# Spreading the bf16 terms of two head groups on two row halves in turns

**Profiler page.** The page is one execution under the profiler, slowest core; times in us unless marked ns, Lnnn a source line. Parts: engine busy times, 40 slices in busy tenths (PEclk is TensorE's granted clock), DMA queues, the critical chain, the costliest instruction groups (busy, mean ns, idle before and its releaser), DMA issues.

```text
span 333.7 us, 7626 instructions; the slowest of 8 cores (331.7 to 333.7 us)
## 1 busy us (share of the span) xinstructions
PE 311.6 (93%) x2686; PEld 202.7 (61%) x2686; DVE 257.6 (77%) x516; ACT 237.7 (71%) x510; POOL 67.4 (20%) x113
## 2 busy tenths in 40 slices
PE   8969998999999999999999999999998899998696
PEld 8837433354766877643444656776667666566596
DVE  4798999988892777899979875349629899897753
ACT  2736877779459766878878647755972698988765
POOL 9168110000000000000000000000000466666320
PEclk9998999999999999999999999999999999999779
DMA  6980000000000000000000000000000000000000
GB/s 131 232 279 0 2 4 2 2 0 2 0 4 2 0 0 2 2 0 3 2 3 2 0 2 0 3 0 2 0 2 1 2 0 3 0 2 3 1 2 18
DMA packets 3252, 5.95 MB, mean 18 GB/s; under 512 B 784, under 2 KB 1936, under 8 KB 3216
## 3 DMA queue, kind: packets, MB, share of 16 engines
q1 hardware_dynamic: 3216, 5.46, 6.1%
HBM read 5.33 MB, written 0.13 MB: 16 GB/s over the span
## 4 chain that ended last, share of the span: by engine, by line
PE 70%; DVE 21%; ACT 4%; issue 4%; POOL 0%; ACTq 0%; DVEq 0%; POOLq 0%
PE banks L1333 11%; PE banks L1224 7%; PE banks L1295 6%; PE banks L1138 6%; PE banks L1317 6%; DVE neg_max L1722 5%; PE banks L1232 5%; PE banks L1211 4%; PE banks L1264 4%; PE banks L1284 4%; PE banks L1161 3%; PE banks L1170 2%; PE banks L1177 2%; PE banks L1358 2%; DVE L0s_terms L1736 2%
## 5 line engine op out<-in xcount | busy, mean ns | idle before, releaser
L1492 ACT ACTIVATE probs<-banks 128x512 f32<-128x512 f32 x128 | 70.3, 595 | 15.5 <-PE banks L1317 14.2
L1722 DVE TENSOR_REDUCE neg_max<-banks 128x2 f32<-128x1024 f32 x64 | 75.7, 1217 | 6.4 <-PE banks L1284 6.1
L1138 PE MATMUL banks<-mean_weights 128*128 128x128 f32 x270 | 45.8, 304 | 1.2 <-POOL complement L1045 1.2
L1091 POOL TENSOR_TENSOR hidden<-hidden,out_sums 128x256 f32<-128x256 f32 x10 | 7.3, 735 | 190.5 <-ACT out_sums L1505 190.5
L1138 PEld LDWEIGHTS banks<-mean_weights 128*128 128x128 f32 x270 | 39.5, 212 | 8.3 <-issue 5.5
L1333 PE MATMUL banks<-probs,v_ones 128*32 128x256 f32 x512 | 39.6, 390 | 0.1
L1533 ACT ACTIVATE probs<-banks,neg_max_scaled,quant_scalars 128x512 f32<-128x512 f32 x32 | 24.6, 776 | 6.2 <-POOL neg_max_scaled L1106 6.2
L1224 PE MATMUL banks<-identity,cross_scores 128*77 128x128 f32 x144 | 25.4, 281 | 0.1
L1295 PE MATMUL banks<-parts,term_rows 128*128 128x256 bf16 x192 | 25.4, 283 | 0.0
L1224 PEld LDWEIGHTS banks<-identity,cross_scores 128*77 128x77 f32 x144 | 17.7, 147 | 8.6 <-issue 3.8
L1113 POOL TENSOR_SCALAR probs<-probs,prob_reciprocals 128x512 f32<-128x512 f32 x32 | 21.7, 692 | 5.5 <-DVE prob_reciprocals L1827 4.8
(11 more groups left out here) (170 smaller groups left out, 626.2 us busy)
## 6 DMA issues: line engine op xcount, KB each, us to landing
weights<-weights_in SPq DMA_DIRECT2D x3, 512.0 KB, 10.5
weights<-weights_in SPq DMA_DIRECT2D x3, 256.0 KB, 9.7
weights<-weights_in SPq DMA_DIRECT2D x1, 704.0 KB, 7.8
weights<-weights_in SPq DMA_DIRECT2D x1, 448.0 KB, 10.3
weights<-weights_in SPq DMA_DIRECT2D x2, 192.0 KB, 7.6
term_rows<-term_rows_in SPq DMA_DIRECT2D x4, 96.0 KB, 3.6
weights<-weights_in SPq DMA_DIRECT2D x1, 320.0 KB, 10.9
x<-x_t SPq DMA_DIRECT2D x2, 128.0 KB, 2.5
```

Of the source, the lines that this page charges most:

```text
L1138: nc.tensor.matmul(banks[:, place, 0:128], mean_w[:, :], mean_w[:, :], start=True, stop=True)
L1492: nc.scalar.activation(P[:, p.place["probs", (a, s, g, kt)], SEQ * e:SEQ * e + SEQ], bank(("score_t", args)), ACT.Exp, scale=SCALE[a]).the ...
L1722: nc.vector.tensor_reduce(nmax[:, ATTENTIONS.index(a), s, u, h:h + PAIR], banks[:, place:place + PAIR, :], AX.X, ALU.max, negate=True).the ...
```

**Timings so far.**

| what | value |
|---|---|
| time, median of 3 runs | 336.79 us (335.98 to 364.01) |
| the profiled execution's own time | 335.59 us |
| its span, slowest core | 333.7 us |
| spans of the 8 cores | 331.7 to 333.7 us |
| busy TensorE / VectorE / ScalarE / GpSimd | 311.6 / 257.6 / 237.7 / 67.4 us |
| chain that ended last: TensorE / VectorE / ScalarE / issue | 70% / 21% / 4% / 4% |
| the spread products' share of that chain | 6.5% |
| granted TensorE clock, mean of the slowest core | 0.985 |

**Reference program.**

```python
q = x @ Wq
k, v = jnp.split(ctx @ Wkv, 2, axis=-1)
scores = jnp.einsum('bid,bjd->bij', q, k) * SCALE     # layer 1 has biases too
probs = jax.nn.softmax(scores, axis=2)
return jnp.einsum('bij,bjd->bid', probs, v)
```

**Change tried.** Two groups of four heads are spread by one step: group 2n from rows 0 to 63 and group 2n+1 from rows 64 to 127, product after product in turns, into two neighbouring banks. For this the columns of q and k are put in another order on the host, so that the two groups lie in different row halves, and the 0/1 matrices hold two groups instead of four (half the memory to clear, the same four loads, all of which are now waited for). The banks are the pairs (2, 3) and (4, 5). The table of priorities is replaced; the number of products and of ScalarE moves stays.

```diff
@@ -117,16 +117,15 @@
 SECOND_BANKS = (2, 3)
 LAST_BANKS = (2, 3, 4)
...
-
-
-RINGS = {"dense": DENSE_BANKS, "first": DENSE_BANKS + SECOND_BANKS + PV_BANKS, "spread": SECOND_BANKS + PV_BANKS, "late": DENSE_BANKS + SECOND_BANKS,
+SPREAD_BANKS = (2, 4)
+
+
+RINGS = {"dense": DENSE_BANKS, "first": DENSE_BANKS + SECOND_BANKS + PV_BANKS, "spread pairs": SPREAD_BANKS, "late": DENSE_BANKS + SECOND_BANKS,
          "pairs": PAIR_BANKS, "second": SECOND_BANKS, "last": LAST_BANKS, "pv0": PV_BANKS[:1], "pv1": PV_BANKS[1:]}
 
 
 def dense(kind, name):
 
-    if kind == "spread":
-        return "spread"
     if name in ("L0n1", "L0s") and kind in ("center", "variance", "to_q", "to_k", "to_v") or kind in ("context_k", "context_v"):
         return "first"
     return "late" if name in LATE else "dense"
@@ -183,133 +182,135 @@
...
-LEAD = {('load', 2): -38.5, ('load', 3): 4.6, ('load', 4): -38.7, ('load', 5): 61.4, ('load', 7): 11.8,
...
+LEAD = {('load', 2): -86.1, ('load', 3): -52.8, ('load', 4): 144.3, ('load', 5): -86.9, ('load', 6): 44.5,
...
-SWITCH = {"x_score": "half", "int_score": "rows", "score": "half", "score_t": "half", "times_v": "quarter", "int_times_v": "quarter", "cross_times_v": "quarter"}
+SWITCH = {"spread": "half", "x_score": "half", "int_score": "rows", "score": "half", "score_t": "half", "times_v": "quarter", "int_times_v": "quarter", "cross_times_v": "quarter"}
...
@@ -441,10 +442,12 @@
                     masks = [add("vector", "mask_q", a, s, j, after=[y]) for j in range(GROUP)]
         if exact:
             spread = {}
-            for g in range(GROUPS):
+            y = None
+            for n in range(GROUPS // HALVES):
                 for w in "kq":
-                    y = add("tensor", "spread", a, s, w, g, after=[*parts[w], *spread.values()])
-                    spread[w, s, g] = add("scalar", f"spread_{w}", a, s, g, after=[y])
+                    y = add("tensor", "spread", a, s, w, n, after=[*parts[w], y])
+                    for g in range(HALVES * n, HALVES * n + HALVES):
+                        spread[w, s, g] = add("scalar", f"spread_{w}", a, s, g, after=[y])
             stacked = spread
         elif own and "q" in sides:
             stacked = [masks, *stacked[1:]]
@@ -643,7 +646,7 @@
     if kind == "center_vectors":
         return "first", key, ("vectors_centred", key)
     if kind == "spread":
-        return dense(kind, args[0]), key, (f"spread_{args[2]}", (args[0], args[1], args[3]))
+        return "spread pairs", key, tuple((f"spread_{args[2]}", (*args[:2], HALVES * args[3] + b)) for b in range(HALVES))
     if kind == "turn_max":
         return dense(kind, args[0]), key, ("q_max", key)
     if kind == "score":
@@ -718,7 +721,7 @@
 
     def in_ring(ring):
 
-        if ring != "pairs":
+        if not ring.endswith("pairs"):
             return {b: free[b] for b in RINGS[ring]}
         return {b: None if None in (free[b], free[b + 1]) else max(free[b], free[b + 1]) for b in RINGS[ring]}
 
@@ -784,14 +787,14 @@
                 ring, key, empty = product
                 name = (kind, key) if not ring.startswith("pv") else ("pv_bank", key)
                 place = first_free(in_ring(ring))[1]
-                taken = (place, place + 1) if ring == "pairs" else (place,)
+                taken = (place, place + 1) if ring.endswith("pairs") else (place,)
 
                 since, spare = first_free({b: free[b] for b in DENSE_BANKS + SECOND_BANKS}) or (t, place)
                 gap = min(gap, t - since)
                 p.spare[name] = spare, emptied.get(spare)
                 p.place[name], p.place_before[name] = place, [emptied[b] for b in taken if b in emptied]
...
-                    read = empty[i] if kind == "int_score" else empty
+                    read = empty[i] if kind in ("int_score", "spread") else empty
                     holder.setdefault(read, []).append(b)
                     emptied[b], free[b] = read, None
...
-        select = sb("term_rows", [128, GROUPS, 2, PARTS, PAIR, 128], mybir.dt.uint16)
+        select = sb("term_rows", [128, HALVES, 2, PARTS, PAIR, 128], mybir.dt.uint16)
...
                 sp.wait_ge(*at("select_cleared", ()))
-                for g in range(GROUPS):
-                    r = slice(32 * g, 32 * g + 32)
-                    sp.dma_start(select[r, g, :, :, :, :], select_in[r, :, :, :, :]).then_inc(*mark(f"select_load{g}", (), 16))
+                for b in range(GROUPS):
+                    r = slice(32 * b, 32 * b + 32)
+                    sp.dma_start(select[r, b % HALVES, :, :, :, :], select_in[r, :, :, :, :]).then_inc(*mark(f"select_load{b}", (), 16))
...
@@ -1285,17 +1288,20 @@
                                                  start=True, stop=True)
                         i.then_inc(*mark("scored", args))
                     elif kind == "spread":
-                        a, s, w, g = args
+                        a, s, w, n = args
                         emptied((kind, args))
-                        pe.wait_ge(*at(f"select_load{g}", ()))
+                        for b in range(GROUPS):
+                            pe.wait_ge(*at(f"select_load{b}", ()))
                         for part, name in enumerate(("hi", "mid", "lo")):
                             pe.wait_ge(*at(f"{w}_{name}", (a, s)))
                         for b in range(PAIR):
                             for part in range(PARTS):
-                                i = nc.tensor.matmul(bank((kind, args))[:, S * b:S * b + S],
-                                                     select[:, g, "qk".index(w), part, b, :].bitcast(BF16),
-                                                     parts[:, s, part if w == "q" else 5 - part, :],
-                                                     start=part == 0, stop=part == PARTS - 1)
+                                for c in range(HALVES):
+                                    r = slice(HEAD_ROWS * c, HEAD_ROWS * c + HEAD_ROWS)
+                                    i = nc.tensor.matmul(banks[:, p.place[kind, args] + c, S * b:S * b + S],
+                                                         select[r, n, "qk".index(w), part, b, :].bitcast(BF16),
+                                                         parts[r, s, part if w == "q" else 5 - part, :],
+                                                         start=part == 0, stop=part == PARTS - 1)
                         i.then_inc(*mark("terms_spread", args))
...
                     elif kind == "spread_k":
                         a, s, g = args
-                        act.wait_ge(*at("terms_spread", (a, s, "k", g)))
+                        n, c = divmod(g, HALVES)
+                        act.wait_ge(*at("terms_spread", (a, s, "k", n)))
                         nc.scalar.activation(spread[a, "k"][:, g, :, S * s:S * s + S],
-                                             bank(("spread", (a, s, "k", g))).rearrange("p (b t) -> p b t", t=S), ACT.Identity,
+                                             banks[:, p.place["spread", (a, s, "k", n)] + c, :].rearrange("p (b t) -> p b t", t=S), ACT.Identity,
                                              bias=col("max_rows")).then_inc(*mark("spread_k", args))
                     elif kind == "spread_q":
                         a, s, g = args
-                        act.wait_ge(*at("terms_spread", (a, s, "q", g)))
+                        n, c = divmod(g, HALVES)
+                        act.wait_ge(*at("terms_spread", (a, s, "q", n)))
                         nc.scalar.activation(spread[a, "q"][:, g, :, S * s:S * s + S],
-                                             bank(("spread", (a, s, "q", g))).rearrange("p (b t) -> p b t", t=S),
+                                             banks[:, p.place["spread", (a, s, "q", n)] + c, :].rearrange("p (b t) -> p b t", t=S),
                                              ACT.Copy).then_inc(*mark("spread_q", args))
                     elif kind == "context_k":
                         a, = args
@@ -1925,10 +1933,10 @@
     w = {"L0.up": a["L0_xattn_Wff1"], "L0.down": tall(a["L0_xattn_Wff2"]), "L1.up": a["L1_xattn_ff_w1"],
          "L1.down": tall(a["L1_xattn_ff_w2"]), "L3.up": a["L3_xattn_ff_w1"], "L3.down": tall(a["L3_xattn_ff_w2"])}
     for n, (q, k, v, o) in plain.items():
-        rows = (lambda m: m) if n in SELF else by_halves if n in EXACT_CROSS else by_dim
+        rows = (lambda m: m) if n == "L3s" else by_dim if n == "L3c" else by_halves
         w.update({f"{n}.q": rows(q), f"{n}.k": rows(k), f"{n}.v": v,
                   f"{n}.o": by_group(o, BLOCKS if n in QUANT else PAIR)})
-    vectors = {f"{n}.b{x}": b if n in EXACT_SELF else by_halves(b) for n, three in biases.items() for x, b in zip("qk", three)}
+    vectors = {f"{n}.b{x}": by_halves(b) for n, three in biases.items() for x, b in zip("qk", three)}
     vectors["max_rows"] = max_rows()
 
     def vector(name, cols):
```

(11 more changed lines are left out.)

**Outcome.** The kernel now needs 0.73% less time.

The changed kernel took 333.86 us (median of 4 runs, 333.72 to 333.91) against 336.45 us before: the ratio is 0.9927, with a 95% interval of 0.9908 to 0.9947. It is faster by 2.6 us, less than 1%, where the forecast, from 336.79 us, had 5.6 us. One of the four executions of the kernel before was in a slower state (364.01 us) and lifts its median, so the ratio compares the other three, 335.98, 336.10 and 336.79 us, and by it the gain is 2.5 us.

The account below looks back on a forecast made before the run. TensorE was taken as the bound in both self-attentions, VectorE close beside it. From 336.79 us, 3 us won in the first and 2.5 us in the second (5.6 us in all) gave 331.2 us, range 327 to 336 us.

Parts of the forecast that it names:

- no other work changes: Whole kernel: apart from the spreads no work changes, though all orders are planned anew, which can shift 1 or 2 us either way.
- The TensorE work saved: Spread products, both self-attentions: twelve take about 0.75 us instead of 1.42 us, 16 x 0.67 = 10.7 us less TensorE work.
- half of it would be won: Both self-attentions: saved TensorE time counts only where another engine isn't full, about half, 3 us plus 2.5 us.
- The split by attention: Gain by stage: 3 us in the first self-attention and 2.5 us in the second.
- VectorE as the reason why half is lost: Self-attentions: VectorE's row maxima have little air, 6.1 of 7 us busy, then 9.9 of 10.
- ScalarE's moves: Emptying the two banks of every pair still takes ScalarE 1.25 us, eight pairs of banks needing 10 us in each attention.
- a pair now waits for ScalarE: Spreads in each attention: a pair waits on ScalarE, emptying two banks in 1.25 us, rather than on TensorE.
- The clock as the way to the other side: New orders and two-pair ring leave TensorE waiting for ScalarE, its clock falls (0.84): 338 us; no chance of its own given.

**Why the direction was right and the gain half of the forecast.**

The kernel took 333.86 us against 336.45 us before, 2.6 us less, where 5.6 us less was forecast.

**The main cause: the overlap brought what was forecast, but the pairs of banks, the new orders and their fillers took two thirds of it back.** With the same orders, pairs of banks and fillers, but the spread products on whole rows again, the kernel took 339.92 us. So the overlap of row halves, a product on rows 0 to 63 running beside one on rows 64 to 127, is worth 6.1 us (339.92 - 333.86), and everything else in the change costs 4.1 us (339.92 against 335.86 us of the kernel before on the same chip; the two give 2.0 us together and not 2.6 us, because the kernel before took 336.45 us beside the changed one). The step that failed was the sentence that no other work changes and that new orders can shift 1 or 2 us either way. It stood in the sum at nothing and measured 4.1 us on the side of loss; and other work did change, by 21 fillers (products whose result nobody reads, which the planner puts where it expects TensorE to wait), 5.7 us of TensorE's busy time.

**The TensorE work saved** in the spreads, the products with 0/1 matrices, was put at 10.7 us. Their busy time fell from 25.4 to 14.1 us; 24 products took 1.48 us, and 2.78 us on whole rows. This step held. That half of it would be won, 5.5 us, held as a number: 6.1 us.

**The split by attention** did not hold in the second. 3 us were forecast in the first self attention and 2.5 us in the second. The first ended 1.9 us earlier (last transposed score at 80.5 instead of 82.4 us) and was 3.0 us shorter from its own first spread, which came at 14.4 instead of 13.3 us; why it came later stays open. The second took 61.9 us from its first spread to its last transposed score, against 61.2 us: the overlap was worth 3.7 us there (65.6 us on whole rows), and the rest of the change cost 4.4 us. What was overlooked is that a step which spreads two groups at once doubles what stands ahead of the first score: 48 products in 2.94 us instead of 24 in 2.89 us. The halved price was spent on the doubled number. On whole rows the doubling is seen bare: the first score came 6.6 us after the first spread instead of 3.4 us.

Of the 4.4 us, 1.8 us belong to the fillers: with whole rows and without fillers, four cores kept their clock at 1.00 and took 63.8 to 63.9 us for the stage, where it was 65.6 us with fillers. In the kernel before, spreading two groups ahead of the first score made the stage 1.7 us longer; as that also moved its other orders, this is a hint and not a share. The remainder stays open.

**VectorE as the reason why half is lost** was the forecast's reason, and it doesn't carry. The row maxima are 60% of the chain from 34 to 74 us in the changed kernel, and 31% in the kernel before. Yet with the maxima over half the columns, which takes 0.53 us off each of 64, the kernel got only 3.4 us faster (330.44 us), and the overlap was worth 6.7 us there (337.17 against 330.44 us) instead of 6.1 us. So half of the maxima's work hides 0.6 us of it. The two savings nearly add up: 2.8 us by half maxima on whole rows and 6.1 us by the overlap make 8.9 us, and both together gave 9.5 us. That the number for "half" came out near the truth is therefore in part luck. What takes the other 4.6 us of the 10.7 us stays open. One part can be seen: from 13 to 34 us the granted clock stood at 0.92 with the overlap and at 1.00 on whole rows, so some of the freed time there went to slower products. Against the kernel before that is no loss, as its clock stood at 0.92 there too.

**ScalarE's moves** stayed at 0.60 to 0.69 us each, as forecast. The Trainium skill says as much in "TensorEngine Tiling (Array Packing)", under PSUM Bottleneck, that tiling speeds up TensorE but not the emptying of PSUM; this trace agrees, 1.27 us for two moves after the change. That a pair now waits for ScalarE held at the start of the second attention: without fillers the chain of waits ahead of the first score runs through four moves, 2.13 us, and the first score came 4.1 us after the first spread instead of 3.4 us.

**The clock as the way to the other side**, TensorE waiting for ScalarE until its clock falls, for 338 us, did not happen in the changed kernel. Without 35 fillers in the two self attentions the kernel took 337.44 us, with a granted clock of 0.83 from 120 to 150 us instead of 1.00. So the mechanism exists; that its time is near 338 us is luck, as the forecast added that figure up from no terms. In "TensorE: Matmul & The Clock Gate", Part 1, the Trainium skill says that an idle TensorE is throttled and that activity releases it; the runs agree, with 0.83 of the clock without the fillers and 1.00 with them.

**What to carry to other kernels.**

When two small products are paired to overlap, count what the pair forces ahead of the first consumer: pairs that halve a product's price and double how many must be done first bring nothing at the start of a stage. Price the rest of such a change by one run that keeps its orders and takes only the overlap out; here it split a gain of 2.6 us into 6.1 us won and roughly 4 us lost. A share of 60% in the chain of waits is not what the engine is worth, when another is nearly as full: taking off nearly half of that work gave 3.4 us. And look at all cores: the price of the fillers showed only on those whose clock held.

**What the runs showed of the hardware.**

Products on the two row halves overlapped although they weren't issued in turns: with three products of one half, then three of the other, twelve took 0.82 to 0.84 us, as in turns (0.82 to 0.83 us), against 1.47 us on whole rows, and the kernel took 333.81 us against 333.86 us. In both kernels the trace has the products start two by two, 0.11 us from pair to pair. In "TensorE: Matmul & The Clock Gate", Part 3 (The mechanism), the Trainium skill says of TensorE's products that they start and end in program order. In that order the second half could begin only with the third product of the first, and twelve products could not pair fully, so the measurement goes against it here.

TensorE's granted clock fell in the second self attention when the fillers went: to 0.83 from 120 to 150 us on the slowest core, a mean of the two levels 1.2 and 2.4 GHz, with TensorE busy for 25.4 of 30 us, where it had been 1.00 and 27.9 us. Cores that run the same program on one chip at the same time part ways in this: on whole rows without fillers four cores stood at 1.00 over that window and four at 0.89 to 0.94, with TensorE busy for 27.4 us on all, and that attention took 63.8 to 63.9 us on the first and 65.1 to 67.1 us on the others.
